# The small network on both partition halves, expert activations of all pairs kept on chip, and a new order of steps

**Profile.** How to read it: one execution, slowest core, us unless ns; L and a number is a source line. 1 busy time by engine, 2 the same in 40 slices (tenths; PEclk the granted TensorE clock), 3 DMA queues, 4 the chain that set the end, 5 groups by cost and what they waited for, 6 DMA issues and landing times.

```text
span 497.1 us, 12120 instructions
## 1 busy us (share of the span) xinstructions
PE 439.5 (88%) x4762; PEld 366.8 (74%) x4762; DVE 374.0 (75%) x944; ACT 300.2 (60%) x564; POOL 61.4 (12%) x107
## 2 busy tenths in 40 slices
PE   2569989999999999999999999999999999884384
PEld 1238868878887897888888798789788888861263
DVE  5576667888898878978896889868895878448652
ACT  1426474686577837792886477773778288622551
POOL 3003001100310023001400041002300030002001
PEclk9978999999999999999998999899998999896578
DMA  3930000000001000100001000100000000000000
GB/s 109 328 118 12 12 2 1 23 1 3 1 3 33 1 1 0 32 0 0 0 0 32 0 0 0 32 0 0 2 12 1 3 2 1 12 1 0 1 2 21
DMA packets 15298, 9.99 MB, mean 20 GB/s; under 512 B 1014, under 2 KB 13856, under 8 KB 15264
## 3 DMA queue, kind: packets, MB, share of 16 engines
q1 hardware_dynamic: 15264, 9.51, 6.5%
HBM read 8.46 MB, written 1.05 MB: 19 GB/s over the span
## 4 chain that ended last, share of the span: by engine, by line
PE 77%; DVE 12%; ACT 4%; issue 3%; SPq 1%; POOL 1%; DMA 0%; ACTq 0%; DVEq 0%; POOLq 0%
PE pair L587 24%; PE hid L520 7%; PE hid L521 5%; PE hid L522 5%; PE at L690 3%; PE ra L609 3%; PE at L617 3%; PE mix L557 3%; PE at L772 2%; DVE sumD L1079 2%; PE ra L636 2%; PE mix L784 2%; DVE DT L1082 2%; PE ra L625 2%; PE at L721 2%
## 5 line engine op out<-in xcount | busy, mean ns | idle before, releaser
L821 ACT ACTIVATE hT<-hid,vecs 128x256 f32<-128x256 f32 x256 | 104.0, 478 | 83.9 <-PE hid L522 82.5
L587 PEld LDWEIGHTS pair<-w,hT 128*64 128x64 f32 x2048 | 117.6, 143 | 16.7 <-issue 11.7
L587 PE MATMUL pair<-w,hT 128*64 128x128 f32 x2048 | 128.5, 284 | 1.0 <-ACT hT L821 0.9
L520 PE MATMUL hid<-slotsT_hi,w_hi 128*128 128x256 f32 x256 | 83.0, 324 | 1.3 <-ACT hT L821 0.9
L521 PE MATMUL hid<-slotsT_lo,w_hi 128*128 128x256 f32 x256 | 72.6, 284 | 0.0
L522 PE MATMUL hid<-slotsT_hi,w_lo 128*128 128x256 f32 x256 | 72.4, 283 | 0.0
L520 PEld LDWEIGHTS hid<-slotsT_hi,w_hi 128*128 128x128 f32 x256 | 48.8, 191 | 12.7 <-ACT hT L821 9.9
L521 PEld LDWEIGHTS hid<-slotsT_lo,w_hi 128*128 128x128 f32 x256 | 49.2, 192 | 0.4
L522 PEld LDWEIGHTS hid<-slotsT_hi,w_lo 128*128 128x128 f32 x256 | 49.0, 191 | 0.0
L487 POOL TENSOR_TENSOR f_pow<-f_pow_in,power 128x2 f32<-128x2 f32 x8 | 5.7, 708 | 291.3 <-DVE f_pow_in L1214 291.3
L821 ACT ACT_TABLE_LOAD x22 | 28.2, 1283 | 0.4
(11 more groups left out here) (223 smaller groups left out, 855.5 us busy)
## 6 DMA issues: line engine op xcount, KB each, us to landing
exps<-in_L_ffn_w SPq DMA_DIRECT2D x4, 512.0 KB, 7.9
w<-in_L_ffn_w SPq DMA_DIRECT2D x4, 512.0 KB, 7.7
x_in<-in_x SPq DMA_DIRECT2D x8, 128.0 KB, 2.4
ctx_in<-in_ctx SPq DMA_DIRECT2D x8, 128.0 KB, 2.2
out<-res SPq DMA_DIRECT2D x8, 128.0 KB, 1.8
P<-in_L_ffn_fc_q SPq DMA_DIRECT2D x2, 256.0 KB, 4.3
P<-in_L_ffn_fc_scales SPq DMA_DIRECT2D x2, 256.0 KB, 5.0
PT<-in_L_ffn_slot_embeds SPq DMA_DIRECT2D x1, 256.0 KB, 3.0
```

The lines of the kernel that those rows point to most:

```text
L520: pe.matmul(out, lhsT[0], rhs[0], start=True, stop=False)
L587: ins = pe.matmul(pair[64 * k:64 * k + 64, 128 * b:128 * b + 128], hT[:, p % 2, k, c, 64 * b:64 * b + 64], w2[:, 2 * p + k, c, :], start=( ...
L821: ins = act.activation(hT[:, e // 2 % 2, e % 2, c, :], hid[half][:, TOK * (c % 2):TOK * (c % 2) + TOK], ACT.Gelu, bias=vecs[:, C_B1 + HC * ...
```

**Timings so far.**

| what | before |
| --- | --- |
| median of 3 runs, us | 497.66 |
| range of the runs, us | 497.6 to 498.81 |
| the profiled execution's own time, us | 499.23 |
| its span in the profile, us | 497.1 |
| mean granted TensorE clock | 0.945 |
| PE busy, us (share) | 439.5 (88%) |
| PEld busy, us (share) | 366.8 (74%) |
| DVE busy, us (share) | 374.0 (75%) |
| ACT busy, us (share) | 300.2 (60%) |
| POOL busy, us (share) | 61.4 (12%) |
| chain that ended last, by engine | PE 77%, DVE 12%, ACT 4%, issue 3% |

**Computes.**

```python
x = x + _L0_xattn_ref(_layernorm(x), ctx, ctx)    # q * decayed running sum of k*v
x = x + _L0_ffn_ref(_layernorm(x), ...)           # soft mixture of 8 experts, 64 slots each
x = x + _L1_xattn_ref(_layernorm(x), ctx, ctx, ...)
x = x + _L1_ffn_ref(_layernorm(x), ...)           # residual + 0.5 * dequantised SiLU network
```

```python
xn = rmsnorm(x, norm_gamma); sn = rmsnorm(slot_embeds, slot_norm_gamma)
logits = einsum('bnd,esd->bnes', xn, sn)
dispatch = softmax(logits, axis=1)
combine = softmax(logits.reshape(b, n, e * s), axis=-1)
slots = einsum('bnd,bnes->besd', xn, dispatch)
h = gelu(einsum('besd,edh->besh', slots, w1) + b1)
eo = einsum('besh,ehd->besd', h, w2) + b2
out = einsum('bmd,bnm->bnd', eo, combine)

probs = softmax(scores, axis=-1)                  # scores = QK^T / sqrt(8), 16 heads
feats = stack([scores.mean((-2, -1)), scores.max(-1).mean(-1), var(probs, ddof=1).mean(-1)])
hidden = gelu(feats @ w1.T + b1); hidden = gelu(hidden @ w2.T + b2)   # 64 wide
t = exp(clip(hidden @ w3.T + b3, LOG_T_MIN, LOG_T_MAX))
attn = softmax(qk / (2.0 * t), axis=-1)
```

**Patch.** The small network of the attention put its two sequence parities side by side in the free dimension, on 64 partitions; now they lie on the two partition halves, with block-diagonal weights. `hT` has a place for each of the four expert pairs. `P` and `PT` lie in the memory of the exponentials `e1` and `e2`, and `KM` and `Dm` take over the start-up data that had shared memory with them. The chains of small operations for the two norms in a row are shortened with one power of -0.5 over two columns; the second power of the feed-forward goes. The first block's `y1` and `x1` are formed by fused operations for each tile. All four high halves of the slots are made on ScalarE. `ORDER` and `STEPS_AT` are new. The diff, cut:

```diff
-         ("second", 0, 3), ("first", 5), ("first", 6), ("first", 7), ("first", 8), ("first", 9), ("second", 1, 0), ("second", 1, 1),
-         ("second", 1, 2), ("second", 1, 3), ("first", 10), ("first", 11), ("first", 12), ("second", 2, 0), ("second", 2, 1), ("second", 2, 2),
+         ("second", 0, 3), ("first", 5), ("first", 6), ("first", 7), ("first", 8), ("second", 1, 0), ("second", 1, 1), ("second", 1, 2),
+         ("second", 1, 3), ("first", 9), ("first", 10), ("first", 11), ("first", 12), ("second", 2, 0), ("second", 2, 1), ("second", 2, 2),
...
-    "pe": {"attend": (0, 1, 3, 4, 11, 14, 21, 21, 21, 25, 27, 27, 29, 31, 32), "feed": (4, 5, 18), "turn": (0,),
-           "route": (5, 12, 18, 20, 20, 27, 28, 28), ...
-           "last_attend": (0, 6, 11, 13, 13, 13, 13, 13, 13, 28, 28, 29, 29, 32, 32), "last_feed": (9, 23, 32)},
+    "pe": {"attend": (0, 2, 4, 5, 9, 13, 20, 21, 22, 26, 27, 27, 29, 31, 32), "feed": (3, 5, 19), "turn": (2,),
+           "route": (4, 11, 11, 19, 19, 27, 28, 28), ...
+           "last_attend": (0, 1, 1, 5, 6, 6, 6, 21, 21, 28, 28, 28, 28, 32, 32), "last_feed": (13, 27, 32)},
-    "dve": {"attend": (0, 0, 0, 2, 3, 3, 9, 14, 14, 15, 22, 22, 22, 23, 26, 28, 32), "feed": (0, 1, 16), "turn": (1,),
-            "route": (1, 5, 6, 10, 18, 19, 19, 19, 22, 22, 27, 29), ...
-            "last_attend": (0, 5, 6, 6, 6, 14, 14, 21, 21, 21, 25, 25, 25, 25, 25, 25, 32), "last_feed": (1, 24, 32)},
+    "dve": {"attend": (0, 0, 1, 7, 7, 7, 8, 9, 9, 9, 18, 18, 18, 27, 27, 31, 32), "feed": (0, 5, 12), "turn": (3,),
+            "route": (3, 5, 6, 6, 7, 17, 17, 17, 17, 19, 19, 29, 29), ...
+            "last_attend": (0, 0, 0, 0, 0, 0, 0, 0, 0, 1, 15, 20, 24, 24, 25, 25, 25), "last_feed": (11, 11, 31)},
-    "act": {"attend": (0, 1, 4, 16, 16, 20, 20, 20, 23, 24, 24, 29, 32), "feed": (6, 8), "turn": (2,),
-            "route": (2, 11, 17, 20, 21, 23, 23, 26, 29, 30), ...
+    "act": {"attend": (1, 2, 6, 13, 15, 19, 21, 21, 23, 24, 24, 27, 32), "feed": (7, 7), "turn": (1,),
+            "route": (1, 12, 13, 21, 21, 23, 23, 26, 28, 28), ...
...
-        P, fc1_q, fc2_q, fc1_s, fc2_s = places("P", T * H * S, ...
-        PT, w_rows, slot_rows, slot_sq = places("PT", T * HP * 128, ...
+        P = e1
+        PT = exps[:, T * H * S:].rearrange("p (j c q) -> p j c q", j=T, c=HP)
+        KM, fc1_q, fc2_q, fc1_s, fc2_s = places("KM", GB * HP * S, ...
+        Dm, w_rows, slot_rows, slot_sq = places("Dm", T * H * S, ...
...
-        hT = sb("hT", 2, 2, HC, TOK)
+        hT = sb("hT", EP, 2, HC, TOK)
...
             def attend(g):                          # GpSimd
-                pool.wait_ge(s["f_pow_asked"], nth(g, 2, 1))
-                pool.tensor_tensor(f_pow[:, :], f_pow_in[:, :], power[:, 0:T], ALU.pow).then_inc(s["f_pow_ready"], 1)
+                pool.wait_ge(s["f_pow_asked"], nth(g, 1, 1))
+                pool.tensor_tensor(f_pow[:, :], f_pow_in[:, :], power[:, :], ALU.pow).then_inc(s["f_pow_ready"], 1)
                 yield
             def feed(g):
-                pool.wait_ge(s["f_pow_asked"], nth(g, 2, 2))
-                pool.tensor_tensor(f_pow[:, :], f_pow_in[:, :], power[:, 0:T], ALU.pow).then_inc(s["f_pow_ready"], 1)
-                yield
...
             def attend(g):                          # TensorE
-                for par in range(2):
-                    for f, rows in enumerate((mean_rows[:, par, :, :], mx[:, :, :], var[:, :, :])):
-                        ins = pe.matmul(mix[0:MH, TH * par:TH * par + TH], m1_row[:, :] if f == 0 else m1_half[:, par, f, :],
-                                        rows, start=(f == 0), stop=(f == 2))
+                for f in range(3):
+                    for par in range(2):
+                        ins = pe.matmul(mix[MH * par:MH * par + MH, 0:TH], m1_row[:, :] if f == 0 else m1_half[:, par, f, :],
+                                        (mean_rows[:, par, :, :], mx[:, :, :], var[:, :, :])[f], start=(f == 0), stop=(f == 2))
...
-                    ins = pe.matmul(mix[64 * par:64 * par + 64, 192:192 + TH], m3_wide[:, :], h2[:, TH * par:TH * par + TH],
-                                    start=True, stop=True)
+                    ins = pe.matmul(mix[64 * par:64 * par + 64, 192:192 + TH], m3_half[:, par, :], h2[:, :], start=True, stop=True)
...
             def route(g):                           # ScalarE
-                    act.wait_ge(s["slots_up"], nth(g, 2 * T, 2 * j + 2))
-                    act.activation(slotsT_hi[:, :, 2 * j + 1, :], slot_banks[j][1].rearrange("p (e k) -> p e k", e=E),
-                                   ACT.Copy, scale=vecs[:, C_G1:C_G1 + 1]).then_inc(s["slots_act"], 1)
+                    for par in range(2):
+                        act.wait_ge(s["slots_up"], nth(g, 2 * T, 2 * j + par + 1))
+                        act.activation(slotsT_hi[:, :, 2 * j + par, :], slot_banks[j][par].rearrange("p (e k) -> p e k", e=E),
+                                       ACT.Copy, scale=vecs[:, C_G1:C_G1 + 1]).then_inc(s["slots_hi_ready"], 1)
...
             def route(g):                           # VectorE
+                dve.wait_ge(s["r_up"], nth(g, 1, 1))
+                for j in range(T):
+                    ins = dve.scalar_tensor_tensor(y1[:, j, :], x_in[:, j, :], r_mv[:, j, 0:1], ra[0][:, 128 * j:128 * j + 128],
+                                                   ALU.subtract, ALU.mult)
+                link(ins)
+                yield
                 dve.wait_ge(s["r_pow_ready"], nth(g, 2, 1))
-                link(centred(y1, x_in, r_mv, r_pow))
-                dve.wait_ge(s["r_up"], nth(g, 1, 1))
-                link(dve.tensor_tensor(y1[:, :, :], y1[:, :, :], ra[0][:, 0:TOK].rearrange("p (j d) -> p j d", j=T), ALU.mult))
...
-                dve.tensor_tensor(x1[:, :, :], x_in[:, :, :], y1[:, :, :], ALU.add).then_inc(s["x1_ready"], 1)
+                for j in range(T):
+                    ins = dve.scalar_tensor_tensor(x1[:, j, :], y1[:, j, :], r_pow[:, j:j + 1], x_in[:, j, :], ALU.mult, ALU.add)
+                ins.then_inc(s["x1_ready"], 1)
...
-                link(dve.tensor_tensor(r_small[:, 0, :], r_pow[:, 0:T], r_pow[:, T:2 * T], ALU.mult))
-                link(dve.tensor_scalar(r_small[:, 1, :], r_small[:, 0, :], 1e-12, None, ALU.max))
-                link(dve.reciprocal(r_small[:, 2, :], r_small[:, 1, :]))
-                link(dve.scalar_tensor_tensor(r_small[:, 3, :], r_small[:, 2, :], float(D) ** 0.5, r_pow[:, 0:T], ALU.mult, ALU.mult))
-                centred(xn, x1, r_mv, r_small[:, 3]).then_inc(s["xn_ready"], 1)
+                link(dve.scalar_tensor_tensor(r_scale[:, :], r_pow[:, 0:T], float(D) ** 0.5 * 1e12, r_pow[:, T:2 * T], ALU.mult, ALU.min))
+                centred(xn, x1, r_mv, r_scale).then_inc(s["xn_ready"], 1)
...
-                    dve.tensor_scalar(slotsT_hi[:, :, 2 * j, :], slot_banks[j][0].rearrange("p (e k) -> p e k", e=E),
-                                      vecs[:, C_G1:C_G1 + 1], None, ALU.mult).then_inc(s["slots_dve"], 1)
...
             def attend(g):                          # VectorE, its end
-                dve.tensor_scalar(f_pow_in[:, :], f_mv[:, :, 1], EPS, None, ALU.add).then_inc(s["f_pow_asked"], 1)
+                dve.tensor_scalar(f_pow_in[:, 0:T], f_mv[:, :, 1], EPS, None, ALU.add)
+                dve.tensor_scalar(f_pow_in[:, T:2 * T], f_mv[:, :, 1], 1.0 + EPS, EPS * EPS, ALU.mult, ALU.add).then_inc(s["f_pow_asked"], 1)
...
             def feed(g):
-                dve.wait_ge(s["f_pow_ready"], nth(g, 2, 1))
-                link(dve.tensor_copy(f_small[:, 0, :], f_pow[:, :]))
-                link(dve.tensor_tensor(f_small[:, 1, :], f_small[:, 0, :], f_small[:, 0, :], ALU.mult))
-                link(dve.tensor_tensor(f_small[:, 2, :], f_small[:, 1, :], f_mv[:, :, 1], ALU.mult))
-                dve.tensor_scalar(f_pow_in[:, :], f_small[:, 2, :], EPS, None, ALU.add).then_inc(s["f_pow_asked"], 1)
-                link(centred(y3, x3, f_mv, f_small[:, 0]))
-                dve.wait_ge(s["f_pow_ready"], nth(g, 2, 2))
-                link(dve.tensor_tensor(f_small[:, 3, :], f_small[:, 0, :], f_pow[:, :], ALU.mult))
-                ins = centred(h3, x3, f_mv, f_small[:, 3])
-                ins.then_inc(s["h3_ready"], 1)
-                dve.memset(wait_pad[:, :], 0.0).then_inc(s["y3_ready"], 1)
+                dve.wait_ge(s["f_pow_ready"], nth(g, 1, 1))
+                centred(h3, x3, f_mv, f_pow[:, T:2 * T]).then_inc(s["h3_ready"], 1)
+                centred(y3, x3, f_mv, f_pow).then_inc(s["y3_ready"], 1)
```

More of the change, by code:

```diff
@@ L83 @@
-    "act": {"attend": (0, 1, 4, 16, 16, 20, 20, 20, 23, 24, 24, 29, 32), "feed": (6, 8), "turn": (2,),
-            "route": (2, 11, 17, 20, 21, 23, 23, 26, 29, 30), "later_consts": (9, 17), "split_later": (8, 8),
+    "pe": {"attend": (0, 2, 4, 5, 9, 13, 20, 21, 22, 26, 27, 27, 29, 31, 32), "feed": (3, 5, 19), "turn": (2,),
```

(70 more changed lines are left out.)

29 lines of the change are left out of this document (7 added, 22 removed).

**Predicted.** TensorE was taken to bound the loop, and chains the ends. Savings of 4.2 + 3.2 + 1.5 + 0.9 = 9.8 us, taken as 9.2, gave 488.5 us, range 484.5 to 494.0.

**Effect.**

| what | before | after |
| --- | --- | --- |
| median, us | 497.86 | 478.60 |
| range of the runs, us | 497.6 to 498.81 | 477.42 to 478.99 |
| span of the profiled execution, us | 497.1 | 475.4 |
| mean granted TensorE clock | 0.945 | 0.964 |
| PE busy, us | 439.5 | 424.6 |

The account below looks back on a forecast made before the run.

Parts of the forecast that it names:

- the limit: Steady loop: TensorE bounds it, busy 48.80 of 50 us; only its work or its few stalls can give time.
- The small network's waits: Loop: two activation waits per group shrink as expert pieces separate three products; 0.6 us for each of seven groups, 4.2 us.
- Fewer small VectorE operations buy nothing by themselves: Loop: VectorE has slack at 42.05 of 50 us, so five to eight fewer operations per group gain nothing alone.
- the columns hardly change: Loop: TensorE's matmul columns stay nearly the same; no saving was counted for them.
- The end: After the loop: removing second-power round trips shortens chains, 3.2 us in the last group plus 1.5 from the group before.
- the round trip of the feed-forward's second power in the last group: After the last attention: 2.44 us VectorE, 0.73 GpSimd and 0.17 go, less 0.18 for an added operation; 3.2 us.
- that of the group before: Ahead of the last group's V and y2: the same trip, 2.01 us of gap, goes; 1.5 kept of about 3 us.
- The deduction: End: h3's two operations and transposes move ahead of the first small product, so of about 3 us only 1.5 remains.
- The start: Start chain: slot copies leave VectorE and three small operations go, against x1's split; 0.9 us net saved.
- The copies of the slots on ScalarE: Start: the slots' high halves move to ScalarE, taking one 0.67 us VectorE operation off the chain.
- the shorter chain to `xn`: Start: three small VectorE operations go, while x1's split costs about 0.5 us; part of the 0.9 us net.
- The rival: Loop: ScalarE work delays expert activations, TensorE waits 1 us or more per group for hT; near 501 us, slower 0.04.

**Why the prediction missed.**

**The direction and the limit were right.** The prediction took TensorE for the limit of the loop and the ends for chains of single links, and forecast 9.2 us less. The kernel became 19.3 us faster. TensorE is still busy 49 of 50 us in the loop after the change, and the ends gave 9.2 of the 21.7 us that the span lost.

**The small network's waits: they went, but they are not the whole of the term.** The prediction counted 0.6 us for each group, from spreading the three small products over the pieces between which they stand. The period at full clock went from 52.7 to 51.9 us, 0.8 less, or 5.9 us over the loop where 4.2 were counted. The two waits of 0.49 us, ahead of the second and the third of them, are gone, but a wait of up to 0.7 us for the second exponential came in their place, so only 0.3 us of the 0.8 is less waiting. The rest is that TensorE is busy for 50.9 us of a group instead of 51.5, a term that the prediction put at nothing. With the three products put together again in the kernel after, the period rose by 0.9 us and the kernel took 484.1 us instead of 478.6. In the kernel before, with the positions alone changed, the period did not fall (52.8 us). So what the positions give hangs on the rest of the change. The new order of the pieces, the larger `hT`, the slot copies on ScalarE and the fused operations were not run apart.

**The clock in the loop: left out, the main miss.** The prediction summed waits and operations at a fixed clock. Before, the granted clock fell to half (1.2 GHz) four times in the loop, each time behind the small network's twelve narrow products and two waits, 2.4 us in which TensorE did little; the 64 expert products behind one such stretch took 5.38 us instead of 3.71. After has none, which is, by an estimate from the periods, 6.6 us of the 12.5 that the loop lost. It is the largest single term of the outcome: all else in the loop gives 5.9 us, and the 8.0 us of the end have several causes. The page before showed it, as the four 8s among the 9s of the clock's line, and the two periods, 52.7 and 54.35 us, priced it. With only the small network on both partition halves, the kernel before took 491.5 us: its period was 0.15 us shorter, and three of the four stretches were gone. With only positions changed (the small network's three products apart, and the route's logits and first exponential moved out of their way), it took 495.9 us, its period was no shorter, and all four were gone. So either change to that thin stretch takes most or all of the half clock out of the loop of the kernel before. But where the three products were moved without the logits, the clock still fell three times (510.4 us), and there TensorE had been idle for 1.4 to 2.8 us ahead of the first of them. What lowers the clock exactly stays open: in groups 0 to 2 before, the same products and waits did not do it, and with the three products together again and the alternation of the first undone in the kernel after (485.1 us) it did not come back, though 2.3 of the 2.4 us of thin work did. Every one of these changes also moved the times at which the thin stretches come, and no run moved those alone. The Trainium skill, TensorE: Matmul & The Clock Gate, section A second HAM failure mode: psum-queue depth-cycling, tells of a kernel whose clock swung between its two levels because TensorE idled briefly and often between groups of products. By that rule the trace agrees in kind, as each fall came behind two idle times of 0.49 us, but such idle times are not enough here: with two waits of 0.75 and 0.47 us back in the kernel after, the clock in the loop stayed full.

**"Fewer small VectorE operations buy nothing by themselves" in the loop: wrong.** That step was read from the kernel before, where TensorE never waited in the loop for the feed-forward's `h3`. With the chain of two powers put back into the kernel after, the period rose from 51.9 to 53.2 us and the kernel took 493.0 us, 14.4 more. 0.9 us of each period is TensorE waiting for `h3`, whose transposes stand one piece earlier in the new tables; over the loop the longer periods are 7.7 us. Of the rest, 6.4 us came at the end and 2.0 us at the start of its profiled execution, and at least 3.5 us of the end and probably the 2.0 us are half clock, not the chain. The new order of steps needs the short chain. How much the short chain would give under the old tables was not run.

**The first small product's layout: the term was missing, and is small.** It keeps TensorE busy for 0.54 us of a group instead of 0.89, because products of the two partition halves now alternate and overlap. The prediction said that the columns hardly change, and they do not; the overlap it did not see. With the alternation undone in the kernel after, the product took 0.68 us and the period rose by 0.13 us. With the layout alone in the kernel before, the period fell by only 0.15 us: the product was 0.35 us shorter and was followed by a longer wait (0.72 us instead of 0.49) for an activation that queues on ScalarE behind an expert GELU. The Trainium skill, TensorE: Matmul & The Clock Gate, section Part 3: Packing small matmuls — row/col tiling, says that small products on different parts of the array run at the same time; the trace agrees, as the twelve are issued in about 0.4 instead of 0.7 us.

**The end: right in mechanism, too small.** The prediction gave 3.2 us for the round trip of the feed-forward's second power in the last group and 1.5 for that of the group before; the end lost 8.0 us. Ahead of the last group's `y2` it was 2.9 us, where about 3 were counted before a deduction of 1.5. The deduction, for `h3` and its transposes moving ahead of the small products, was wrong: from `y2` to the first small product it took 0.9 us less, not more, and from there to the feed-forward's products 0.6 less. From there to the last `h3` it was 2.0 instead of 3.2 us, as VectorE first finishes the output of the group before it. And 1.5 us came from the clock: the last group's eight products took 2.01 us at full clock instead of 3.52 at half.

**The start: right in size, in part by another term.** 0.9 us was forecast, and 1.2 us came. The copies of the slots on ScalarE gave 0.7 us, as counted, and the shorter chain to `xn` 0.1 us net instead of 0.2. Another 0.5 us lies between the logits and VectorE's first reduction of them, which no run explains.

**The rival was wrong in this change.** It had the slot copies and the small activations stand in front of expert activations, and TensorE wait 1 us or more for `hT` in each group. TensorE's waits for `hT` in the loop are 1.6 us in all, against 0.4 before. But the runs show how near that lies: with the positions of the small network alone moved in the kernel before, and the route's steps left where they stood, the kernel took 533.6 us.

So the 21.7 us between the spans of the two profiled executions (the medians differ by 19.3) are, by the two traces, 6.6 us of half clock in the loop, 5.9 us of shorter periods in it, 8.0 us at the end and 1.2 us at the start. The first step that failed is the one that priced the loop at a fixed clock; the others are the work of TensorE taken as unchanged, the small VectorE operations taken as worth nothing, and the deduction at the end.

**What to carry to other kernels.**

Where the granted clock is not level in the steady part, find what stands ahead of each dip, and count the dips as a price of that thin stretch: here two periods of one loop, 52.7 and 54.35 us, gave it. A shorter product in front of a wait gives little if the wait's end is set by another engine's queue, as some 0.35 us here gave 0.15. Busy times of single forms of a product can overlap: the sum of three forms said 0.8 us for a group where the product got 0.35 us shorter. Positions in a fixed order of issue are coupled: moving three products and their two activations cost 35 us; with one exponential moved out of their way the cost was 12.5 us, a wait for another engine; with the logits moved too there was none. A shortened chain may be what a new position stands on.

**What the runs showed of the hardware.**

The granted clock fell to half in a loop in which TensorE was busy for 48.7 of 50 us, behind two idle times of 0.49 us each among narrow products, and it stayed there for 3.41 us each time. The same kernel also meets different clocks from one execution to another: with the first small product's order alone undone, four executions took 479.0 to 485.0 us, the one at 479.0 with a mean granted clock of 0.968 and the others with 0.947 to 0.951. Only the one at 485.0 has a trace, and it lies 7.6 us above that of the kernel after, 5.9 of them in the last 50 us. A difference of some 5 us that arises only there is therefore not by itself evidence of a slower chain.
